# A token, attention, expert and key-lookup network on one core: the loop's pieces in another order, the second index table kept over from the body before

### What is the reference?

```python
h = patches @ W_patch + b_patch + pos            # 32 images of 49 patches; then coords, spinor, norm, W_out
h = concat([h, txt], axis=1)                     # 49 + 77 = 126 tokens of 128 per image
h = h + attention0(layernorm(h))                 # "a": low-rank q and kv, rope, causal mask, 8 heads
h = h + experts(layernorm(h))                    # "b": 32 experts, the best 2 per token
h = h + attention1(layernorm(h))                 # "b": 8 heads, no mask
q = layernorm(h)                                 # "b": queries of the lookup
qh = (q @ Wq.T + bq).reshape(-1, 8, 2, 64)
s, idx = top_k(einsum('nhcf,hcef->nhce', qh, keys), 8)
all_scores = s[:, :, 0, :, None] + s[:, :, 1, None, :]
best_s, best_pos = top_k(all_scores.reshape(-1, 8, 64), 8)
indices = all_idx at best_pos                    # 64 rows of a table of 16384 per token
x = einsum('nd,nhkd->nhk', q, w_down[indices])   # "e" from here on
vals = gelu(x) * softmax(best_s)
out = h + einsum('nhk,nhkd->nd', vals, w_up[indices])
```

### Which lines change?

All pieces of the loop body stand in another order on TensorE, ScalarE and VectorE, and an expert's two matmul steps are pieces of their own (`b_mh`, `b_mv`; `b_mN` was `mN`). The second index table is picked at the end of the body, as the first is, copied from PSUM to `idx_next`, and from there to `idx` in the next body (`e_idx1`); the index tables move from bank 6 to bank 5 of PSUM. The sums of the rows are transposed back into bank 7, where they were gathered, and the next sums wait for the addition that reads them. At the start the patch weights are a pack of their own, loaded from ScalarE's queue, the other token weights come after the first patches and text, and each first use waits for its own load, the mask's in front of the first scores. The list of the start changes in the same manner as the body's.

```diff
 SCHEDULE = {
     "pe": """
-        a_x b_hnT1 a_cs z_up7a b_logits a_ck m0 a_enh z_up7b m1 m2 z_back1 a_xnT m3 a_h0 m4 m5 a_hnT m6 a_down
-        m7 m8 a_cT m9 m10 m11 a_q m12 m13 m14 m15 m16 a_k e_up0a a_v a_scoresa a_scoresb b_hnT2 e_up0b
-        b_q a_pTa x_spread1 b_k a_pTb a_pva a_pvb b_v b_scoresa b_scoresb e_up1a e_up1b e_up2a b_pTa b_pTb b_pva
-        b_pvb b_oT b_out a_oT e_up2b e_up3a b_hnT3 e_up3b b_qha b_qhb e_back0 b_keys0a b_keys1a a_out b_spread0 e_up4a
-        e_up4b e_up5a e_up5b e_up6a e_up6b
+        a_x b_hnT1 a_cs b_logits b_mh0 a_ck b_mh1 b_mv1 a_enh b_mh2 b_mv2 b_mh3 b_mv3 b_mh4 a_xnT b_mv4 b_mh5
+        b_mv5 b_mh6 a_h0 b_mv6 b_mh7 b_mv7 b_mh8 z_up7a a_hnT b_mv8 a_down z_up7b b_mh9 b_mv9 b_mh10 z_back1
+        b_mv10 b_mh11 b_mv11 b_mh12 a_cT b_mv12 b_mh13 b_mv13 a_q b_mh14 a_k b_mv14 e_up0a b_mh15 b_mv15 b_mv16
+        a_v e_up0b a_scoresa a_scoresb b_hnT2 e_up1a b_q a_pTa b_k a_pTb a_pva b_v b_scoresa b_scoresb e_up1b
+        a_pvb b_pTa b_pTb b_pva b_pvb b_oT b_out e_up2a e_up2b b_hnT3 b_qha b_qhb b_keys0a e_up3a e_up3b e_back0
+        e_up4a b_keys1a e_up4b a_oT b_spread0 a_out e_up5a e_up5b e_up6a b_spread1 e_up6b
     """.split(),
...
     "dve": """
-        z_dots7a z_dots7b z_values7a b_norm1 a_x a_cs b_router a_enh m1 m2 m3 z_sum1 e_take a_h0 m4
-        e_dots0a m5 m6 a_down m7 m8 m9 e_dots0b m10 m11 a_q e_values0a m12 m13 m14 m15 m16 a_k b_norm2
-        x_best1a a_scoresb x_best1b x_softmax x_idx1 e_dots1a e_dots1b e_values1a e_dots2a a_pvb
-        e_dots2b e_values2a e_dots3a b_scoresb e_dots3b e_values3a b_pvb e_dots4a b_out e_dots4b
-        e_sum0 e_values4a e_dots5a e_dots5b b_keys0a b_keys0b b_best0a b_best0b b_keys1a b_keys1b
-        a_out e_values5a b_idx0 b_softmax e_dots6a e_dots6b e_values6a
+        b_norm1 a_x a_cs b_router b_m1 a_enh z_dots7a b_m2 b_m3 e_sm1_1 z_dots7b b_m4 z_values7a b_m5 e_idx1
+        a_h0 b_m6 b_m7 b_m8 a_down b_m9 z_sum1 e_take b_m10 b_m11 e_dots0a e_dots0b b_m12 e_values0a a_q
+        e_dots1a b_m13 e_dots1b a_k b_m14 e_values1a b_m15 b_m16 b_norm2 a_mx1 e_dots2a a_mx2 e_dots2b b_mx1
+        b_mx2 a_pvb e_sm2_1 e_dots3a e_values2a e_dots3b e_dots4a b_pvb e_dots4b e_values3a b_out e_values4a
+        e_dots5a e_dots5b e_values5a b_keys0a b_keys0b e_sum0 b_best0a b_best0b b_keys1a b_idx0 e_dots6a
+        e_dots6b b_keys1b b_best1a e_values6a b_best1b b_sm1_0 a_out b_sm2_0 b_kept1
     """.split(),
...
-        idx_ps = ps[0:LANES, 6, 3 * D:3 * D + 2 * GCOLS].rearrange("p (j c) -> p j c", j=2)
+        idx_ps = ps[0:LANES, 5, 0:2 * GCOLS].rearrange("p (j c) -> p j c", j=2)
...
-            sp.dma_start(packed["tok"][:, :], packs["tok"]).then_inc(loaded["tok"].sem, 16)
             load_patches(0)
             load_txt(0)
+            sp.dma_start(packed["tok"][:, :], packs["tok"]).then_inc(loaded["tok"].sem, 16)
...
                 if isinstance(pair, int):
-                    pe.wait_ge(loaded["tok"].sem, 16)
+                    pe.wait_ge(loaded["patch"].sem, 16)
...
             def a_scores_a(pair):
+                if isinstance(pair, int):
+                    pe.wait_ge(mask_sb.sem, 2)
...
-                        pe.wait_ge(yT_sb.sem, yT_sb.at(pair, j - 1))
+                        pe.wait_ge(y_sb.sem, y_sb.at(pair, j))
...
-
-                    pe.wait_ge(y_sb.sem, y_sb.at(pair, j))
-                    pe.transpose(ps[0:S, 6, 2 * D:3 * D], yT[:, j, :], ident).then_inc(y_mm.sem, 1)
+                    pe.transpose(ps[0:S, 7, 2 * D:3 * D], yT[:, j, :], ident).then_inc(y_mm.sem, 1)
...
-            pe.wait_ge(consts.sem, N_CONSTS)
...
             def a_cT(pair):
+                if isinstance(pair, int) and pair == 0:
+                    act.wait_ge(loaded["at0"].sem, 16)
+                    copy(mask16[:, :], W("at0", "mask")).then_inc(mask_sb.sem, 1)
...
+            act.dma_start(packed["patch"][:, :], packs["patch"]).then_inc(loaded["patch"].sem, 16)
+            act.sem_inc(yT_sb.sem, 2)
             act.wait_ge(loaded["tok"].sem, 16)
-            act.wait_ge(loaded["at0"].sem, 16)
-            act.sem_inc(yT_sb.sem, 2)
-            copy(ident16[:, :], ident[0:S, 0:S]).then_inc(consts.sem, 1)
-            copy(mask16[:, :], W("at0", "mask")).then_inc(consts.sem, 1)
+            copy(ident16[:, :], ident[0:S, 0:S]).then_inc(mask_sb.sem, 1)
             run(SCHEDULE["act"], pieces(True), a=0)
...
-                dve.wait_ge(idx_mm.sem, idx_mm.at(pair, j + 1))
-                dve.tensor_copy(idx[:, j, :], idx_ps[:, j, :]).then_inc(idx_ready[j].sem, 1)
+                if j == 0:
+                    dve.wait_ge(idx_mm.sem, idx_mm.at(pair, 1))
+                    dve.tensor_copy(idx[:, 0, :], idx_ps[:, 0, :]).then_inc(idx_ready[0].sem, 1)
+                else:
+                    dve.tensor_copy(idx[:, 1, :], idx_next[:, :]).then_inc(idx_ready[1].sem, 1)
+
+            def b_kept1(c, pair):
+
+                dve.wait_ge(idx_mm.sem, idx_mm.at(pair, 2))
+                dve.tensor_copy(idx_next[:, :], idx_ps[:, 1, :]).then_inc(c.sem, 1)
+                dve.wait_ge(c.sem, c.after(1))
 
```

More of the change, by code:

```diff
@@ L60, in gathers_of @@
     return QK - 1 if k % (QUARTERS // 2) == QUARTERS // 2 - 1 else QK
-A_STEPS, B_STEPS, E_STEPS, X_STEPS = 45, 175, 155, 29
+A_STEPS, B_STEPS, E_STEPS = 45, 202, 158
 E_MAIN = E_STEPS - (QK + 3)
-N_CONSTS = 5
+N_CONSTS = 3
 SLOTS = 4
@@ L82 @@
     """.split(),
     "act": """
[L84 to L88, removed]
@@ L89 @@
-        e_values6b
+        b_hnT1 b_logits b_m0 a_ck b_m1 b_m2 b_m3 e_softmax1 b_m4 z_dots7b a_xnT b_m5 z_values7a b_m6 b_m7
+        z_values7b b_m8 a_hnT b_m9 z_back1 b_m10 b_m11 a_cT b_m12 b_m13 e_dots0b e_values0a e_values0b b_m14
+        b_m15 e_dots1b e_values1a a_v b_hnT2 a_expsa b_q a_expsb a_pTa a_pTb b_k e_dots2b e_values1b b_v b_expsa
+        b_expsb b_pTa b_pTb e_values2a e_dots3b b_oT e_values2b e_dots4b e_values3a b_hnT3 b_qha b_qhb
+        e_values3b e_dots5b e_values4a e_values4b e_values5a e_back0 a_oT e_values5b e_dots6b e_values6a
@@ L90 @@
+        e_values6b b_softmax0
     """.split(),
     "dve": """
-        z_dots7a z_dots7b z_values7a b_norm1 a_x a_cs b_router a_enh m1 m2 m3 z_sum1 e_take a_h0 m4
-        e_dots0a m5 m6 a_down m7 m8 m9 e_dots0b m10 m11 a_q e_values0a m12 m13 m14 m15 m16 a_k b_norm2
-        x_best1a a_scoresb x_best1b x_softmax x_idx1 e_dots1a e_dots1b e_values1a e_dots2a a_pvb
-        e_dots2b e_values2a e_dots3a b_scoresb e_dots3b e_values3a b_pvb e_dots4a b_out e_dots4b
-        e_sum0 e_values4a e_dots5a e_dots5b b_keys0a b_keys0b b_best0a b_best0b b_keys1a b_keys1b
@@ L102 @@
     "pe": """
[L103 to L106, removed]
+        a_x b_hnT1 a_cs b_logits a_ck b_mh0 a_enh b_mh1 b_mv1 b_mh2 b_mv2 a_xnT b_mh3 b_mv3 a_h0 b_mh4 b_mv4
+        b_mh5 b_mv5 a_hnT b_mh6 b_mv6 a_down b_mh7 b_mv7 b_mh8 b_mv8 a_cT b_mh9 b_mv9 b_mh10 b_mv10 a_q b_mh11
+        b_mv11 b_mh12 b_mv12 b_mh13 b_mv13 b_mh14 b_mv14 b_mh15 b_mv15 b_mv16 a_k a_v a_scoresa b_hnT2 a_scoresb
+        b_q b_k a_pTa a_pTb b_v b_scoresa b_scoresb a_pva a_pvb b_pTa b_pTb b_pva b_pvb b_oT b_out a_oT b_hnT3
+        b_qha b_qhb b_keys0a a_out b_keys1a b_spread0 b_spread1
     """.split(),
     "act": """
-        b_hnT1 b_logits a_ck m0 m1 m2 a_xnT m3 m4 m5 m6 a_hnT m7 m8 a_cT m9 m10 m11 m12 m13 m14 m15
-        a_v b_hnT2 b_q a_expsa b_k a_expsb a_pTa a_pTb b_v b_expsa b_expsb b_pTa b_pTb b_oT a_oT
-        b_hnT3 b_qha b_qhb b_softmax
+        b_hnT1 b_logits a_ck b_m0 b_m1 b_m2 a_xnT b_m3 b_m4 b_m5 b_m6 a_hnT b_m7 b_m8 a_cT b_m9 b_m10 b_m11
+        b_m12 b_m13 b_m14 b_m15 a_v b_hnT2 b_q a_expsa b_k a_expsb a_pTa a_pTb b_v b_expsa b_expsb b_pTa b_pTb
+        b_oT a_oT b_hnT3 b_qha b_qhb b_softmax0
     """.split(),
     "dve": """
-        b_norm1 a_x a_cs b_router a_enh m1 m2 m3 a_h0 m4 m5 m6 a_down m7 m8 m9 m10 m11 m12 m13 m14 a_q
-        m15 m16 a_k b_norm2 a_scoresb b_scoresb a_pvb b_pvb b_out a_out b_keys0a b_keys0b b_best0a
-        b_best0b b_idx0 b_keys1a b_keys1b b_softmax
+        b_norm1 a_x a_cs b_router a_enh b_m1 b_m2 b_m3 a_h0 b_m4 b_m5 b_m6 a_down b_m7 b_m8 b_m9 b_m10 b_m11
+        b_m12 b_m13 b_m14 a_q b_m15 b_m16 a_k b_norm2 a_mx1 a_mx2 b_mx1 b_mx2 a_pvb b_pvb b_out b_keys0a
+        b_keys0b b_best0a b_best0b b_idx0 b_keys1a b_keys1b a_out b_best1a b_best1b b_kept1 b_sm1_0 b_sm2_0
     """.split(),
@@ L121 @@
 PACKS = {
-    "tok": {"w_patch": (128, KCH * D), "pos": (128, NTOK), "b_patch": (128, 1), "w_cs": (128, DC + DS),
+    "patch": {"w_patch": (128, KCH * D)},
+    "tok": {"pos": (128, NTOK), "b_patch": (128, 1), "w_cs": (128, DC + DS),
             "b_cs": (NTOK, DC + DS), "w_emb": (DC + 1, D), "ident": (128, 128), "ln_g": (128, 1),
@@ L264, in fusion_program @@
         idx = sb("idx", [LANES, 2, GCOLS], U32)
+        idx_next = sb("idx_next", [LANES, GCOLS], U32)
         ring = sb("ring", [LANES, SLOTS, QK, 2 * D])
@@ L294, in fusion_program @@
         consts = signal("consts", 0)
+        mask_sb = signal("mask_sb", 0)
```

(76 more changed lines are left out.)

### Where does the old version spend its time?

One profiled execution on the slowest core, in us unless ns is written; L12 is line 12 of the kernel. 1 busy time (PEld: TensorE's weight loads), 2 busy tenths in 40 slices (PEclk: granted clock), 3 DMA queues, 4 the chain that ended last, 5 costly groups with the idle time before them and its releaser, 6 DMA issues.

```text
span 2751.4 us, 44984 instructions
## 1 busy us (share of the span) xinstructions
PE 1812.8 (66%) x10784; PEld 1524.2 (55%) x10784; DVE 1847.8 (67%) x10611; ACT 1138.3 (41%) x3507; POOL 1917.9 (70%) x2020
## 2 busy tenths in 40 slices
PE   5967486775848677584867767586775858665312
PEld 3746365664746566474656646465664746554311
DVE  2567677667777766777776677677667777774621
ACT  1315334362533436253343625334362533444222
POOL 0037777777777777777777777777777777777775
PEclk9868687786868777686877868687776868785555
DMA  3013333333333333333333333333333333333332
GB/s 122 2 52 108 114 108 105 114 104 113 103 113 106 104 114 104 113 103 114 106 106 114 104 112 103 113 106 105 114 105 112 103 109 106 106 107 108 106 107 83
DMA packets 115141, 285.59 MB, mean 104 GB/s; under 512 B 37248, under 2 KB 47776, under 8 KB 114720
## 3 DMA queue, kind: packets, MB, share of 16 engines
q0 software_dynamic: 96768, 264.37, 33.0%
q1 hardware_dynamic: 18208, 19.69, 2.3%
HBM read 277.72 MB, written 2.06 MB: 102 GB/s over the span
## 4 chain that ended last, share of the span: by engine, by line
DVE 28%; POOL 27%; PE 21%; issue 18%; DMA 4%; ACT 1%; DVEq 1%; SPq 0%; POOLq 0%; ACTq 0%
POOL s_ring L404 27%; PE ps L487 17%; DVE s_i L1170 4%; DVE s_s L1159 3%; DVE s_ring L1274 3%; DMA s_ring<-rows,s_idx 3%; DVE s_h L1129 3%; PE ps L763 2%; DVE s_bpos L1189 2%; DMA s_moved_rows<-s_ring 1%; DVE s_best L1184 1%; PE ps L492 1%; DVE s_stats L987 1%; DVE s_picked L1215 1%; DVE s_nmx L1067 1%
## 5 line engine op out<-in xcount | busy, mean ns | idle before, releaser
L404 POOL DMA_INDIRECT s_ring<-rows,s_idx x2016 | 1917.7, 951 | 815.2 <-issue 809.7
L933 ACT ACTIVATE s_ring<-s_ring,s_val 126x128 f32<-126x128 f32 x2016 | 607.3, 397 | 51.4 <-DVE s_val L1297 49.3
L1274 DVE CUSTOM_DVE_ANT_0 s_ring<-s_ring,ps 126x128 f32<-126x128 f32 x2016 | 436.3, 282 | 246.7 <-DMA s_ring<-rows,s_idx 209.9
L763 PE MATMUL ps<-s_w_tok,s_ring 126*128 126x126 f32 x2016 | 412.6, 380 | 268.6 <-ACT s_ring L933 267.0
L763 PEld LDWEIGHTS ps<-s_w_tok,s_ring 126*128 126x128 f32 x2016 | 355.7, 204 | 310.8 <-ACT s_ring L933 301.4
L1129 DVE SCALAR_TENSOR_TENSOR s_h<-ps,s_wmoe,s_h 126x128 f32<-126x128 f32 x1024 | 288.0, 344 | 117.0 <-PE ps L487 89.3
L887 ACT ACTIVATE s_hidT<-ps 128x504 f32<-128x504 f32 x256 | 151.1, 590 | 461.6 <-PE ps L487 461.6
L487 PE MATMUL ps<-s_hnTB,s_w_moe 128*128 128x252 f32 x1024 | 307.2, 428 | 0.0
L487 PEld LDWEIGHTS ps<-s_w_moe,s_hidT 128*126 128x126 f32 x2048 | 275.7, 198 | 39.7 <-issue 21.7
L487 PE MATMUL ps<-s_w_moe,s_hidT 128*126 128x128 f32 x2048 | 281.9, 283 | 10.7 <-DVEq L1135 9.4
L487 PEld LDWEIGHTS ps<-s_hnTB,s_w_moe 128*128 128x128 f32 x1024 | 198.8, 216 | 28.5 <-issue 10.7
(11 more groups left out here) (145 smaller groups left out, 2373.6 us busy)
## 6 DMA issues: line engine op xcount, KB each, us to landing
s_ring<-rows,s_idx POOLq DMA_INDIRECT x2016
s_patches<-patches SPq DMA_DIRECT2D x16, 294.0 KB, 2.9
s_w_moe<-pack_moe SPq DMA_DIRECT2D x1, 4128.0 KB, 16.2
s_moved_rows<-s_ring SPq DMA_DIRECT2D x192, 16.0 KB
out<-s_y SPq DMA_DIRECT2D x32, 63.0 KB
s_h<-txt SPq DMA_DIRECT2D x16, 77.0 KB
s_w_pk<-pack_pk SPq DMA_DIRECT2D x1, 1127.5 KB, 19.1
s_moved_rows<-s_ring SPq DMA_DIRECT2D x64, 15.0 KB
```

Source lines behind the costliest of these rows:

```text
L404: pool.indirect_dma_start(ring[:, k % SLOTS, r, :], None, rows, bass.IndirectOffsetOnAxis(ap=idx[:, k // HQ, col:col + 1], axis=0),).then_ ...
L763: last = pe.matmul(ps[0:D, 7, j * S:(j + 1) * S], row_of(k, r)[:, D:2 * D], ident[0:S, 0:S], start=k % HQ == 0 and r == 0, stop=k % HQ == ...
L933: last = act.activation(row, row, ACT.Copy, scale=val[:, k % 2, r:r + 1])
L1274: dve.tensor_tensor_reduce(out=row, in0=row, in1=qcur[:, k // HQ, :], scale=1.0, scalar=0.0, op0=ALU.mult, op1=ALU.add, accum_out=xd[:, b, ...
```

### How fast was the old version?

| | us |
|---|---|
| median of 3 runs | 2753.8 |
| profiled execution, its own time | 2753.23 |
| its span | 2751.4 |
| PE busy (share of the span) | 1812.8 (66%) |
| DVE (VectorE) busy | 1847.8 (67%) |
| ACT (ScalarE) busy | 1138.3 (41%) |
| POOL (GpSimd) busy | 1917.9 (70%) |

### What did the forecast say?

The prediction took GpSimd's gathers to bound the loop, 157.5 of a 160.4 us period. From 2753.8 us it took 27 for stalls and 3.5 for the start, giving 2723, or 2726 with a first-bodies stall; range 2711 to 2751.

### Did it help?

New time over old: 0.9887, so faster.

The kernel took 2721.95 us, median of 4 runs (2717.84 to 2724.48), against 2753.2 us for the kernel before in the same comparison: a ratio of 0.9887, 95% interval 0.987 to 0.9904. The prediction said 2726 us, with 2711 to 2751.

What follows compares the result with a forecast made beforehand.

Steps and rivals of the forecast that it cites:

- 27 us for 13 stalls: GpSimd's wait before each second half's gathers: 2.1 us in about 13 of 16 pairs should go, 27 us in all.
- 3 to 4 us for the start: Ahead of the first gather: first matmul, then at 11.2 us, needs only patch weights and patches, so starts 3 to 4 us earlier.
- an unchanged tail: Behind the last gather: the 18 us there stay as they were.
- a stall in the first bodies: First loop bodies: the second table's picking now comes ahead of them; a stall allowed for, raising 2723 to 2726 us.
- The extra copy that was to cost VectorE little: VectorE's loop body: an extra 126-column copy and the new order cost little, as VectorE is 67% busy.
- behind the maxima: Second index table in the loop body: picked after the maxima, so late, with a 2.1 us stall per pair.
- some slack for other waits: Waits for a quarter's sums and the first table have slack; the old pair's last quarter leaves the body's start; no size.
- The prediction's way to slower: Loop: late quarter's sums or first table stall GpSimd some 5 us in 14 periods, about 2790 us; slower given 0.09.

### Why was the prediction right, and where it was not?

**The main cause.** GpSimd sets the loop's pace: a gather every 1.25 us, 126 for a pair, 157.5 us. In the kernel before the second index table of a pair came 2.1 us too late for it, in 13 pairs, and GpSimd stood still for 27.2 us in all. The change hands the table over some 43 us before it is needed (42.8 in the pair that was looked at). All 13 stalls are gone, and the time from the first gather to the last fell by 26.8 us, out of 28.8 us by which the profiled span fell. With the table kept, the start and the banks of the change, and all pieces of the loop in their old order the kernel took 2724.82 us, which cannot be told from the 2721.95 us of the whole change: the kept table is enough, and the new order gives nothing besides that could be measured.

**The sum.** It had 27 us for 13 stalls, 3 to 4 us for the start, an unchanged tail: 2723 us, and 3 us were added for a stall in the first bodies. The stalls were 27.2 us; from the last gather's start to the end it took 19.1 instead of 19.0 us; no stall came in the first bodies, so the 3 us were not needed. The extra copy that was to cost VectorE little has 63 columns and not 126, takes 0.22 us for a pair, and VectorE's busy time was 1844.4 us after 1847.8.

**The start.** The prediction let the first matmul start 3 to 4 us earlier, and put 3.5 us for it into the sum. With the patch weights on a queue of their own and no wait for the mask it started at 5.15 instead of 11.24 us, 6.1 us sooner, but the first gather came only 2.1 us sooner in these two traces. So the term was too small where it arises and too large at the first gather, and that it comes near the mean gain over all traces, 4.2 us, is in part luck. Three us of the difference went in one stretch, where the granted clock stood at 0.50 instead of 0.92 and 32 products took 6.7 instead of 3.7 us; in the other traces the same products took 6.65 us once with the old start and 3.69 us once with the new one, so this loss is not shown to come of the change. Over all traces of this case the first gather came at 174.3 to 178.1 us with the old start (3 traces) and at 166.9 to 173.6 us with the new one (5 traces), means 175.6 and 171.4. The start also had its pieces in a new order, and no run tried the two apart; in the two traces the chains from the first matmul to the first gather go over the same steps.

**The reason for the lateness.** The prediction said that the table came late because it was picked in the same body, "behind the maxima". That step was too narrow. With the pick and the copy put ahead of the maxima, and nothing else changed in the kernel before, it took 2749.58 us (0.9956 to 1.0006 of before): where it stalled, the table came no earlier, the maxima came later, and GpSimd stalled for a slot of the ring as well. With only the work on the old pair's last quarter (its last 15 gathers) moved away from the body's head, and the pick left in its place, it took 2729.3 us, and no stall was left. What counts is a closed chain: from a gather over the body to the table that a later gather needs. Before, it ran from a pair's last gather, over that quarter's sums at the body's head, the expert steps and the pick, to the stalled gather in 82.4 us, where the 63 gathers between need 80.0 us (64 times the 1.25 us from one start to the next, 80.3 as they ran); with the rest of the pair it made the period of 160.4 us. Keeping the table cuts the chain at one end, moving the last quarter shortens it at the other. The prediction named the moved quarter only as some slack for other waits.

**How far the hand-over could be late.** In the new kernel the copy that hands the second table over, put behind the maxima of the first attention (stage a), came 1.5 to 8.9 us ahead of need in most pairs and cost nothing that could be measured (2723.26 us); behind the maxima of the second (stage b) it cost a stall of about 9 us in each period and 2845.35 us in all. That VectorE has idle time (68% busy in the new kernel) did not help: its list is in order, and by the chain of waits the rows of the second half that it waits for ahead of the next tables come later by as much as GpSimd was stopped. The order of the body does matter there: with the old pair's last quarter at the head as well it was 2888.46 us.

**The slower side.** The prediction's way to slower was a stall of 5 us in 14 periods from late sums of a quarter or a late first index table. Nothing of it is seen: in the new kernel's trace no gather behind the first waits longer than 0.31 us, and the first table's copy at 1109.18 us lies 13 us before the pair's first gather at 1122.34. Whether bank 7 for the transposed sums and bank 5 for the tables cost or gave anything was not tried apart; with the old order and both of them the time was 2724.82 us, and the kernel with only the last quarter moved, which has neither, lost all stalls too.

The Trainium skill, in "Perfetto Trace Analysis", section "DMA Instruction — SWDGE (GPSIMD)", says that the end shown for a gather issued by GpSimd is when its descriptors (the orders to the DMA engines) have been generated, not when the data has been moved. The trace agrees: a gather takes 0.95 us on GpSimd, and in the kernel before the rows of the one at 1132.85 are there 3.25 us after its start.

### What carries over to other kernels?

Find the engine whose items follow each other at a fixed pitch, multiply pitch by count, and compare with the period of its timeline: 126 x 1.25 = 157.5 of 160.4 us told the limit of the change, 2.9 us a period, of which it won 2.4, while the shares of busy time (GpSimd 70%, VectorE 67%, TensorE 66%) hid it. A stall that comes back each period at the same place was here a closed chain longer than the engine's own work. Cutting it at either end by more than the excess took all of the stall, and what was cut beyond that gave nothing: with a lead of 42.8 us or of 4.1 us the gathers took 2531.0 and 2529.5 us from first to last. Moving the late piece forward past its neighbours in the same list was no cut.

### What did the runs show of the hardware that was not expected?

In both kernels TensorE's granted clock fell to 0.50 while it waited for the first maxima and exponentials, but in the new one it stayed at 0.50 for the products behind them, which took 6.7 us, and in the old one those were granted 0.92 and took 3.7 us. So in these two traces half of what was won at the start was given back within 60 us, in a stretch whose instructions had not changed. It is not a matter of the new start alone: in the eight traces of this case these products took 3.65 to 3.69 us in three, two with the old start and one with the new, and 6.65 to 6.66 us in five, one with the old start and four with the new. What decides when the clock comes back is not shown by these runs.

The usual pitch of the gathers did not depend on what the other engines did: where GpSimd did not stall it was 1.25 us between starts in all eight kernels, whether VectorE waited 119 or 475 us in all for their rows. In each kernel 24 to 40 of the gathers took longer than 1.05 us, up to 1.48, which adds 8 to 11 us to a run.
